# Softmax division of attention sums in their own rows, VectorE reciprocals and GpSimd products, in a macaron layer on eight cores

## The diff under test

The store now keeps all 32 rows of a head, so that each row of sums has a row with the sum of weights at the same place of a second block. Phase C loads both blocks of a unit with the rows as they are, two chunks of 128 rows x 512 tokens each (`KC` is 2). VectorE takes the reciprocals of the second block in place, GpSimd multiplies the two, ScalarE and VectorE split the product as before. The transposes of the sums and of the divided values are gone, and with them `turn0` to `turn3`, `turn_a` and the tiles `attn` and `rc`. The projection is in two stages instead of one. The letters of the orders, the places of the stages of phase C and of the tail of phase A, and the filler matmuls (`SPARE`) are set anew; fillers are issued only at places that the order has.

```diff
--- before.py
+++ after.py
@@ -149,12 +149,12 @@
 
 
 
-FIRST = ("sssmswmwsmsmmwsmmotwssmsmssmmssmsmsswss"
-         "smsmowtssmwwssmswsmsmsswssmswssmwsssmss")
-STEADY = ("msmwmsssmwtssmmossswwsssmmsswssomwsmss"
-          "smmsswtwmsssmwsmsswsmsssmsmsswssmsmwss")
-LAST = ("swsswomsssmssmwstswsswssssssw"
-        "osswssswssswsswssssswssssssws")
+FIRST = ("smsswwsmsssmmmwmmtomssmssswmmsmsmsswssm"
+         "mssoswsmswtwmssmsswssmsmswssswssmmsswss")
+STEADY = ("mmswmsssmwtssmmossswwsssmmsswssomwsmss"
+          "msmsswtwmsssmwsmsswsmsssmsmsswsmssmwss")
+LAST = ("mmsswssomswsstssssswssswwssso"
+        "wssswsssssswswswsssssssswssws")
 
 
 def step_order(plan, g):
@@ -173,22 +173,21 @@
 
 
 
-TAIL_AT = {"stats": 0, "rs": 3, "group_1": 3, "norm": 1, "turn": 5, "hi": 4, "lo": 5, "project_q0": 6,
-           "project_q1": 6, "out_q": 10, "project_k0": 9, "rotate_q": 8, "out_k": 11, "project_k1": 11,
-           "project_v0": 12, "project_v1": 14, "out_v": 14, "spread_v": 11}
+TAIL_AT = {"stats": 2, "rs": 0, "group_1": 5, "norm": 1, "turn": 5, "hi": 5, "lo": 5, "project_q0": 6,
+           "project_q1": 9, "out_q": 7, "project_k0": 9, "rotate_q": 8, "out_k": 7, "project_k1": 11,
+           "project_v0": 12, "project_v1": 14, "out_v": 8, "spread_v": 10}
 
 
 FILLERS = {2: 9, 4: 10, 5: 2}
-SPARE = {29: 4, 53: 3, 22: 6}
-
-
-N_PLACES = ({"attend0": 24, "turn0": 21, "turn1": 25, "turn2": 25, "turn3": 30, "attend1": 29, "attend2": 29,
-            "attend3": 32, "turn_a": 36, "a_hi": 36, "bias": 39, "proj": 46, "a_lo": 38, "rs": 68, "x2":
-            66, "norm": 78}, {"attend0": 70, "turn0": 71, "turn1": 71, "turn2": 71, "turn3": 71,
-            "attend1": 72, "attend2": 75, "attend3": 83, "turn_a": 84, "a_hi": 88, "bias": 95, "proj":
-            91, "a_lo": 100, "rs": 112, "x2": 109, "norm": 123})
-V_PLACES = ({"turn": 81, "hi": 86, "lo": 86, "router": 85, "logits": 86, "gates": 93, "first0": 102, "top": 101,
-            "logits_out": 107, "acc": 113, "gap": 110, "bias": 116, "gates_out": 119, "first1": 118},)
+SPARE = {16: 10, 72: 3}
+
+
+N_PLACES = ({"attend0": 21, "attend1": 26, "a_hi": 40, "bias": 44, "a_lo": 42, "rs": 61, "x2": 54, "norm": 75,
+            "proj0": 48, "proj1": 50, "share0": 21, "share1": 26}, {"attend0": 58, "attend1": 76, "a_hi":
+            93, "bias": 120, "a_lo": 91, "rs": 143, "x2": 113, "norm": 132, "proj0": 93, "proj1": 103,
+            "share0": 58, "share1": 76})
+V_PLACES = ({"turn": 83, "hi": 83, "lo": 79, "router": 87, "logits": 89, "gates": 108, "first0": 105, "top": 108,
+            "logits_out": 99, "acc": 117, "gap": 101, "bias": 114, "gates_out": 123, "first1": 128},)
 
 
 class Kernel:
@@ -205,7 +204,7 @@
         self.x1_v, self.v_v = tiled(scratch("x1", (B * S, D))), tiled(scratch("v", (B * S, D)))
         self.qs = scratch("q_split", (B, 2, DK, 2, H, S // 2))
         self.ks = scratch("k_split", (B, 2, DK, H, S))
-        self.os = scratch("o_sums", (B, GROUPS, HG, DK + 1, S))
+        self.os = scratch("o_sums", (B, GROUPS, HG, 2, DK, S))
         self.place()
         self.w, self.a, self.b, self.c = self.weights(), self.phase_a(), self.phase_b(), self.phase_c()
 
@@ -247,7 +246,6 @@
         m.GT = keep.take("GT", [P, P], FR)
         m.stats = [(keep.take(f"st{n}", [P, TILES, 6]), keep.take(f"mv{n}", [P, TILES, 2]),
                     [keep.take(f"{v}{n}", [P, TILES]) for v in ("ve", "nmean", "rs", "nb")]) for n in range(2)]
-        m.rc = keep.take("rc", [P, TILES, H])
         m.wide = keep.take("wide", [P, 2, P])
         m.eye, m.above = keep.take("eye", [P, 2, P], BF16), keep.take("above", [P, 2, P], BF16)
         m.mx = keep.take("mx", [P, 3, HG, KT // 2])
@@ -313,10 +311,7 @@
         operands(b)
         operands(b)
         c.X = [token_tiles(c0, f"Xc{h}") for h in range(2)]
-        self.sums = H * (DK + 1)
-        self.whole, self.rest = self.sums // P, self.sums % P
-        m.OT = [c0.take(f"OT{h}", [P, self.whole + 1, UNIT]) for h in range(2)]
-        m.attn = token_tiles(c0, "attn")
+        m.OT = [c0.take(f"OT{h}", [P, 2, KC, UNIT]) for h in range(2)]
         m.aT = turned_parts(c0, "aT")
         assert b.at == c0.at
         c.xn = token_tiles(c0, "xnc")
@@ -1138,12 +1133,10 @@
     def sp_store_sums(self, sp, g):
         m, s = self.mem, self.b
         sp.wait_ge(s.sums_out, 2 * g + 2)
-        to = self.os[g // GROUPS, g % GROUPS]
-        for h in range(HG):
-            sp.dma_start(to[h, 0:DK], m.O[g % 2][32 * h:32 * h + DK, :]).then_inc(s.o_stored[g % 2], 16)
-        sp.dma_start(to[:, DK], m.O[g % 2][DK:P:32, :]).then_inc(s.o_stored[g % 2], 16)
-
-    O_STORES = 16 * (HG + 1)
+        sp.dma_start(self.os[g // GROUPS, g % GROUPS].rearrange("h k d n -> (h k d) n"),
+                     m.O[g % 2][:]).then_inc(s.o_stored[g % 2], 16)
+
+    O_STORES = 16
 
     def sp_step_b(self, sp, g):
         s = self.b
@@ -1449,10 +1442,12 @@
 
     def phase_c(self):
         s = self.ffn_state("c", self.mem.c, self.mem.ps[1], self.mem.ps[0],
-                           "o_turned attn_ready a_turned a_hi a_lo proj x2_ready x1_biased")
+                           "below_ready attn_ready a_hi a_lo proj x2_ready x1_biased")
         s.x1_loaded, s.o_loaded, s.out_stored = ([self.sem(f"{n}{h}") for h in range(2)]
                                                  for n in ("x1_loaded", "o_loaded", "out_stored"))
         return s
+
+    SUM_LOADS = 16 * 2 * KC
 
     def sp_load_unit(self, sp, v):
 
@@ -1465,12 +1460,12 @@
             for n in range(2):
                 sp.wait_ge(self.a.x1_stored[n], 16 * UNITS // 2)
         if v >= 2:
-            sp.wait_ge(s.o_turned, TILES * (v - 1))
-        src = self.os[v // 2, :, :, :, v % 2 * UNIT:(v % 2 + 1) * UNIT].rearrange("g h r n -> (g h r) n")
-        sp.dma_start(m.OT[v % 2][:, 0:self.whole, :], src[0:self.whole * P].rearrange(
-            "(c p) n -> p c n", p=P)).then_inc(s.o_loaded[v % 2], 16)
-        sp.dma_start(m.OT[v % 2][0:self.rest, self.whole, :],
-                     src[self.whole * P:self.sums]).then_inc(s.o_loaded[v % 2], 16)
+            sp.wait_ge(s.a_lo, 2 * (v - 1))
+        for kind in range(2):
+            for c in range(KC):
+                src = self.os[v // 2, 2 * c:2 * c + 2, :, kind, :, v % 2 * UNIT:(v % 2 + 1) * UNIT]
+                sp.dma_start(m.OT[v % 2][:, kind, c], src.rearrange("g h d n -> (g h) d n")).then_inc(
+                    s.o_loaded[v % 2], 16)
         if v >= 2:
             sp.wait_ge(s.acc_set, 2 * v - 2)
         sp.dma_start(s.X[v % 2][:], rows(self.x1_v, v)).then_inc(s.x1_loaded[v % 2], 16)
@@ -1492,36 +1487,20 @@
 
         m, s, w = self.mem, self.c, self.w
 
-        def turn_sums(n, i):
-            if n == 0 and i == 0:
+        def proj(n, pair):
+            if n == 0 and pair == 0:
                 pe.wait_ge(self.b.maxed, ALL_GROUPS * ITEMS)
                 pe.wait_ge(self.b.m_out, 2 * ALL_GROUPS)
-            if i == 0:
-                pe.wait_ge(s.o_loaded[n % 2], 32 * (n // 2) + 32)
-            if i < 2 and n > 0:
-                pe.wait_ge(s.x2_ready, 2 * n - 1 + i)
-            if i >= 2:
-                pe.wait_ge(s.attn_ready, TILES * n + i - 1)
-            for c, r in enumerate([P] * self.whole + [self.rest]):
-                ins = pe.transpose(s.psW[:, 2 + i % 2, c * P:c * P + r], m.OT[n % 2][0:r, c, i * P:(i + 1) * P],
-                                   m.ident[0:r, 0:r])
-            ins.then_inc(s.o_turned, 1)
-
-        def turn_attn(n):
-            pe.wait_ge(s.attn_ready, TILES * n + TILES)
-            for pair in range(2):
-                self.turn(pe, s, m.attn, 2 + pair, pair, s.a_turned)
-
-        def proj(n):
+            if n > 0:
+                pe.wait_ge(s.x2_ready, 2 * n - 1 + pair)
             pe.wait_ge(s.a_hi, 2 * n + 2)
             pe.wait_ge(s.a_lo, 2 * n + 2)
-            for pair in range(2):
-                for i in range(2):
-                    t = 2 * pair + i
-                    ins = self.three(pe, s.psW[:, 2 + pair, i * D:(i + 1) * D],
-                                     lambda a, k: m.aT[a][:, k, t * P:(t + 1) * P],
-                                     lambda a, k: w.square["Wo"][a][:, k, :])
-                ins.then_inc(s.proj, 1)
+            for i in range(2):
+                t = 2 * pair + i
+                ins = self.three(pe, s.psW[:, 2 + pair, i * D:(i + 1) * D],
+                                 lambda a, k: m.aT[a][:, k, t * P:(t + 1) * P],
+                                 lambda a, k: w.square["Wo"][a][:, k, :])
+            ins.then_inc(s.proj, 1)
 
         def first(half):
 
@@ -1529,8 +1508,7 @@
             pe.wait_ge(self.b.sums_out, 2 * ALL_GROUPS)
             self.pe_experts(pe, s, 0, 0, half)
 
-        n_stages = {f"turn{i}": lambda n, i=i: turn_sums(n, i) for i in range(TILES)}
-        return ({**n_stages, "turn_a": turn_attn, "proj": proj},
+        return ({"proj0": lambda n: proj(n, 0), "proj1": lambda n: proj(n, 1)},
```

(62 more changed lines are left out.)

## The program it belongs to

```python
x = x + 0.5 * ffn(layernorm(x), Wg, We, be)
x = x + attn(layernorm(x), Wq, bq, Wk, bk, Wv, bv, Wo, bo)
x = x + 0.5 * ffn(layernorm(x), Wg, We, be)

def ffn(h, Wg, We, be):                       # 8 experts, top 2
    probs = softmax(h @ Wg)
    top_vals, top_idx = top_k(probs, 2)
    gates = top_vals / sum(top_vals)
    expert_out = einsum('th,ehd->etd', h, We) + be[:, None, :]
    return sum(gates[..., None] * expert_out[top_idx, tok, :])

def attn(h, ...):
    Q, K, V = split_heads(h @ Wq.T + bq), ...   # 16 heads of 16, rotary on Q and K
    scores = einsum('bhqd,bhkd->bhqk', Q, K) / sqrt(16), causal
    weights = softmax(scores)
    concat = merge_heads(einsum('bhqk,bhkd->bhqd', weights, V))
    return concat @ Wo.T + bo
```

## The kernel as it stood

| quantity | value |
| --- | --- |
| time, median of 3 | 532.64 us (531.52 to 534.73) |
| profiled execution | 532.36 us, span of its slowest core 530.6 us |
| spans of the cores | 525.0 to 530.6 us |
| busy over the span | TensorE 498.1 us (94%), VectorE 415.9 (78%), ScalarE 251.9 (47%), GpSimd 190.7 (36%) |
| shares of the chain that ended last | TensorE 78%, VectorE 8%, issue 4%, GpSimd 3%, DMA 3%, ScalarE 2% |
| transposes of the sums, 48 | 0.272 us each, overlapping |
| transposes of the divided values, 32 | 0.272 us each, overlapping |
| three filler matmuls at place 53 of the last group | 0.97 us |
| GpSimd, two tensors of 128x256 in f32 | 0.737 us |
| copy of the sums to SBUF by ScalarE, 128x512 | 0.603 us |

### Profiler output for the unedited kernel

One profiled execution on the slowest core, in us unless ns is written; L12 is line 12 of the kernel. 1 busy time (PEld: TensorE's weight loads), 2 busy tenths in 40 slices (PEclk: granted clock), 3 DMA queues, 4 the chain that ended last, 5 costly groups with the idle time before them and its releaser, 6 DMA issues.

```text
span 530.6 us, 9257 instructions; the slowest of 8 cores (525.0 to 530.6 us)
## 1 busy us (share of the span) xinstructions
PE 498.1 (94%) x3410; PEld 334.4 (63%) x3410; DVE 415.9 (78%) x910; ACT 251.9 (47%) x529; POOL 190.7 (36%) x256
## 2 busy tenths in 40 slices
PE   1889999999989998999999999999998899999996
PEld 1668888888866553454554545454454778788785
DVE  4798998898776996698989898987425898797864
ACT  3531452432422466587878788878567311212000
POOL 8322446083486963453131313131133032111111
PEclk9999999999999889799999999999899999999999
DMA  8810206137962857181926363615202201101010
GB/s 210 215 41 18 63 20 183 37 99 161 197 179 65 137 96 185 31 117 35 192 46 102 50 95 55 90 25 141 47 1 42 78 27 41 40 0 41 0 51 30
DMA packets 28892, 43.54 MB, mean 82 GB/s; under 512 B 4304, under 2 KB 20536, under 8 KB 28080
## 3 DMA queue, kind: packets, MB, share of 16 engines
q1 hardware_dynamic: 28464, 42.86, 37.2%
q0 software_dynamic: 384, 0.10, 0.1%
HBM read 25.58 MB, written 16.91 MB: 80 GB/s over the span
## 4 chain that ended last, share of the span: by engine, by line
PE 78%; DVE 8%; issue 4%; POOL 3%; DMA 3%; ACT 2%; SPq 1%; POOLq 0%; DVEq 0%
PE ps_upper L504 21%; PE ps_lower L504 16%; PE ps_upper L1426 13%; PE ps_upper L1407 11%; PE ps_lower L1384 7%; PE ps_lower L1391 2%; DMA Qop<-mT 2%; DVE mx L1270 2%; PE ps_upper L492 1%; PE ps_lower L492 1%; PE ps_lower L1506 1%; POOL part L925 1%; PE ps_lower L1364 1%; SPq L1133 1%; PE ps_lower L552 1%
## 5 line engine op out<-in xcount | busy, mean ns | idle before, releaser
L1270 DVE TENSOR_REDUCE mx<-ps_lower 128x2 f32<-128x1024 f32 (+3 forms) x160 | 172.4, 1115 | 36.7 <-PE ps_lower L1391 26.7
L1342 ACT ACTIVATE W<-ps_upper 128x512 f32<-128x512 f32 (+2 forms) x320 | 155.7, 561 | 50.4 <-PE ps_upper L1407 49.0
L1407 PE MATMUL ps_upper<-Qop,Kop 64*128 64x512 f32 (+2 forms) x384 | 93.5, 407 | 2.7 <-DMA Qop<-mT 2.1
L504 PE MATMUL ps_lower<-We,xTa 128*128 128x512 f32 x384 | 95.4, 403 | 0.0
L1384 PE MATMUL ps_lower<-Kop,Qop 64*128 64x512 f32 (+2 forms) x384 | 91.7, 420 | 3.8 <-DVE mx L1270 2.6
L1241 POOL TENSOR_SCALAR_AFFINE_SELECT W<-W 128x512 f32<-128x512 f32 x64 | 40.6, 635 | 147.3 <-ACT W L1342 147.2
L504 PE MATMUL ps_upper<-We,xTc 128*128 128x512 f32 x384 | 93.3, 399 | 0.0
L1426 PE MATMUL ps_upper<-W,V 128*32 128x512 f32 (+3 forms) x768 | 83.0, 512 | 0.9
L504 PEld LDWEIGHTS ps_lower<-We,xTa 128*128 128x128 f32 x384 | 72.7, 192 | 17.0 <-issue 0.2
L504 PEld LDWEIGHTS ps_upper<-We,xTc 128*128 128x128 f32 x384 | 71.6, 189 | 17.2 <-DVE oddc L655 0.3
L1407 PEld LDWEIGHTS ps_upper<-Qop,Kop 64*128 64x128 f32 x384 | 49.0, 189 | 46.9 <-ACT W L1342 37.9
(11 more groups left out here) (149 smaller groups left out, 578.4 us busy)
## 6 DMA issues: line engine op xcount, KB each, us to landing
q_split<-part SPq DMA_DIRECT2D x16, 256.0 KB, 3.1
k_split<-part SPq DMA_DIRECT2D x16, 256.0 KB, 3.9
Qop<-q_split SPq DMA_DIRECT2D x16, 256.0 KB, 6.4
Kop<-k_split SPq DMA_DIRECT2D x16, 256.0 KB, 8.1
rawE<-in_L_ffn_We_dram SPq DMA_DIRECT2D x8, 256.0 KB, 6.9
x<-acca SPq DMA_DIRECT2D x4, 512.0 KB, 4.1
v<-V SPq DMA_DIRECT2D x4, 512.0 KB, 6.0
Qop<-q_split SPq DMA_DIRECT2D x16, 128.0 KB, 7.0
```

Of the source, the lines that this page charges most:

```text
L504: ins = pe.matmul(out, stationary(a, k), moving(b, k), start=(n == 0), stop=(n == total - 1))
L1270: dve.tensor_reduce(out, scores, AX.X, ALU.max, negate=True).then_inc(s.maxed, 1)
L1342: act.activation(W, scores, ACT.Exp, scale=float(DK) ** -0.5).then_inc(s.exps, 1)
L1407: ins = pe.matmul(to, K[half_of(head), head % PAIRS, kt * P:(kt + 1) * P], Q[half_of(head), j, head % PAIRS, c:512], start=True, stop=True)
```

## On the chip

Slower: a run takes 3.8% more time than it did.

The changed kernel took 553.3 us (551.86 to 554.54). Its ratio to the kernel before is 1.0381, with a 95% interval of 1.0329 to 1.0433: slower by 3.8%, some 20 us. In the profiled execution the spans of the cores are 539.4 to 552.8 us, against 525.0 to 530.6 before.

The account below looks back on a forecast made before the run. TensorE was taken to set the pace where the change acts, with VectorE taking over in the expert stage. From 532.6 us, 5.3 us gained in last group and crossing gave 527.3, taken as 527.8 us, range 523.5 to 532.0.

Parts of the forecast that it names:

- TensorE gets back 2.7 us a unit from the transposes: Per unit of 512 tokens: removing twelve transposes of sums and eight of divided values frees 2.7 us of TensorE.
- The doubled load counts 0 with 2 us of doubt: Doubled load of sums, single store in place of five and shuffled other orders: together 0, with 2 us of doubt.
- The last group and the crossing gain 5.3 us: Last attention group and crossing: two units' transposes give 5.4 us; the crossing's chain keeps perhaps 1 us; gain about 5.3.
- A wide reciprocal takes 3.1 us: On VectorE: a reciprocal of 512 elements, at 5.8 ns an element, takes 3.1 us, 6.2 us a unit.
- The expert stage comes out at 0: Expert stage: VectorE rises from 26.66 to about 30.2 us and becomes the limit, losing TensorE's 2.7 us; gain about 0.
- The strongest way to the other side: Expert stage: four wide reciprocals each stall TensorE 2 us; crossing stays chain-bound; about 535.5 us. Chance of slower 0.10.

## Looking back

### Why the prediction was wrong

It forecast 527.8 us (523.5 to 532.0) and a faster kernel. Measured were 553.3 us, slower by 3.8%.

**The main cause.** Three costs made the kernel slower; all are told for core 0, whose span grew by 19.4 us. The wide reciprocals of units 2 and 3 cost 11.4 us in the expert stage: it took 117.3 us with them, 105.9 us with the same reciprocals over 16 columns, and 110.5 us before. The load of unit 1's attention sums, issued ahead of the last softmax maxima, cost 9.6 us in the last group: it took 34.4 us, 24.8 us with this load issued behind the maxima, and 26.2 us before. TensorE stood idle for 2.4 us, and its clock then was at 0.5 for about 20 us. The crossing took 16.7 us instead of 11.6, and 13.5 us once GpSimd's product no longer stood ahead of unit 0's rsqrt. With the load moved alone the whole kernel took 543.25 us, with the narrow reciprocals alone, which leave out the division of two units, 541.4 us, and with the product moved alone 549.4 us. With all three it took 531.38 us, a ratio of 0.9967 (0.9932 to 1.0002) to the kernel before: the loss is gone, but the forecast gain does not appear clearly.

**TensorE gets back 2.7 us a unit from the transposes: right in the expert stage, not seen elsewhere.** In the expert stage a unit took 30.8 us before and 27.8 us once the wide reciprocals were out of its way, 3.0 us less; the stage as a whole fell by 4.6 us for its two units. In the last group and the crossing 5.3 us were forecast. With the load moved and the product moved, core 0 needed 24.8 and 13.5 us for them, 38.3 together, against 37.8 before. It reached the last maxima 1.7 us earlier, so only 1.2 us of the gain are left at the first expert matmul.

**The doubled load counts 0 with 2 us of doubt: wrong, and the first failed step.** It was taken as bytes beside the path. But 2 MB of sums and 1 MB of inputs for units 0 and 1 are issued from 366.4 to 373.7 us on core 3, ahead of the last maxima, which are small and on the path. The lines of the issuing queue on core 3 are the last input of unit 1 and the last maxima, before and after.

```profile
365.60 0.89 SPq L1476 DMA_DIRECT2D Xc<-x  x1
376.87 2.68 SPq L1133 DMA_DIRECT2D Qop<-mT  x4
```

```profile
372.67 1.02 SPq L1471 DMA_DIRECT2D Xc<-x  x1
379.23 2.71 SPq L1128 DMA_DIRECT2D Qop<-mT  x4
```

Between the end of the one and the start of the other lay 10.4 us before and 5.5 us now. TensorE's wait for the maxima was 0.17 us on core 0 before and is 2.42 us now. The work put into this place is about the same, three transposes and six fillers before (0.60 and 1.66 us) and ten fillers now (2.56 us), so it is the data that are later. No run separates the doubled bytes from the larger number of transfers (eight of sums instead of four) and from the redone order, in which the last maxima follow the load sooner. The wait itself is only a small part of the cost: with ten filler matmuls in the wait, and the maxima as late as before, the stretch fell from 34.4 to 27.6 us. On core 0 6.8 us were the clock's and 2.8 us the late data's (27.6 against 24.8 with the load moved). The granted clock was 0.51 from 380 to 400 us there, and 1.00 with the fillers. The Trainium skill, TensorE: Matmul & The Clock Gate, Part 1, describes an idle engine dropping to half rate, 1.2 GHz. The trace agrees on the two levels, and the filler run shows that here the idle time, not the missing data, brought the fall.

**The last group and the crossing gain 5.3 us, as the crossing's chain takes back only 1 us: wrong.** The crossing went from 11.6 to 16.7 us. The prediction counted all reciprocals of units 0 and 1 as falling on a VectorE that is busy 8.74 of 30 us in the last group. But unit 1's two stand at places 58 and 76, in the crossing, where VectorE was busy 13.95 of 18 us, and GpSimd's order was not looked at: the product of unit 1 stood at place 58, ahead of unit 0's rsqrt at place 61, so that the rsqrt that TensorE's next work hangs on waited for unit 1's reciprocal, 3.95 us, and its product, 1.26 us. With the product alone moved behind the rsqrt, to place 62, the crossing took 13.5 us and the kernel 549.4 us. The stretch still does not reach the 11.6 us of before. TensorE's clock stayed at 0.53 from 410 to 420 us, and the transposes of the normalized unit, the router's matmuls and those with Wo took 8.7 us instead of 5.4, which is more than the 1.9 us left; that the clock is the cause of them was not tried by a run.

**A wide reciprocal takes 3.1 us: nearly right.** It took 3.34 us, against 0.69 us for a subtraction of the same size. The Trainium skill, VectorE: DVE Perf Modes, First, the fixed hardware budget, says that the reciprocal is an iterative divide with a repeat count of 8. The trace agrees in kind: it took almost five times as long as the subtraction.

**The expert stage comes out at 0: wrong.** VectorE's work grew as summed, to 30.65 us in a window of 34 us, and it took over the pace as forecast. But a unit took 33.4 us and not the 30.2 of VectorE's sum. The sum of busy time is a lower bound, and the order within the unit set the rest. The two reciprocals stand ahead of and behind the first half of tile 1's combining, and the choice of the top two experts follows the second. TensorE waits for the gates that come out of it: `PE ps_lower L607 <- DVE Gw`, 6.3 us in 2 waits from 440 to 500 us on core 3. Behind such a wait its clock falls, and twelve expert matmuls take 4.45 us instead of 2.81. With narrow reciprocals the unit took 27.8 us, 5.6 less: 3.55 us of waits and 1.6 us of slow clock are gone. Two wide reciprocals take 6.7 us of VectorE's time.

**The strongest way to the other side was named, and too small.** The prediction priced the blocked combining at 2 us for each of four wide reciprocals in the expert stage, with a crossing bound by its chain, 535.5 us in all. Those four cost 11.4 us on core 0 instead of 8, and the crossing did not only keep its length but grew by 5.1 us. What was missing altogether was TensorE's clock, which fell behind these waits, and the late maxima.

**What stays open.** Some cores lose 3 to 6 us in the group in which V is loaded: 18.3, 18.6 and 20.7 us on cores 1, 3 and 7 against 14.9 us on core 0 of the changed kernel, and 14.8 to 15.8 us in the kernel before. Part of it is won back elsewhere: the last copy of maxima came at 371.7 to 379.1 us against 372.3 to 377.7 before, some 2 us later on cores 3 and 7 and earlier on the others. Moving the 512 KB store behind the maxima did not cure it (552.46 us). Whether V's load, those of Q and K, or a neighbouring core hold them up was not tried. Nor was a kernel measured in which the reciprocals of units 0 and 1 are narrow, so how much of the crossing's loss is theirs is not known.

### What to carry to other kernels

Where a change makes a transfer larger, look for the small transfer behind it that the pacing engine needs next. The delay costs the late data and then a stretch at half clock, 2.8 and 6.8 us on core 0 here, and to issue the large transfer behind the small one gave 10 us back with one added line. Work moved to an engine with spare time is free only where nothing that the path needs stands behind it in that engine's order: look at the instructions next to it, on each engine that it waits for, and do not add up a unit's busy time alone.

### What the runs showed of the hardware

TensorE's clock fell after a wait of 2.4 us and stayed low although the engine was busy again: on core 3 it was 1.00 from 360 to 380 us, where TensorE was busy 19.4 of 20 us, and 0.50 from 390 to 400 us, where it was busy 9.74 of 10 us. Ten matmuls whose results nobody reads, put into the wait, held it at 1.00 on seven of eight cores from 380 to 400 us. The length of the wait alone does not say how long the clock stays low: after 2.4 us on core 0 it was about 20 us, after 4.0 us on core 5 under 4. Nor does it take a wait of this length. With unit 1's load moved, core 2 had no wait over 0.6 us in the last group, and its clock was 0.50 from 385 to 390 us all the same; its group took 27.6 us instead of 24.8.

VectorE's subtraction of two tensors in SBUF and GpSimd's additions were slower side by side. The view of the tile OT (ns min/median/max) has the subtraction that splits the product, on core 3 of the changed kernel:

```profile
L1566 DVE TENSOR_TENSOR aT<-OT,aT x8: 679/948/1296, 398.6 to 488.2; 128x512 fp32r<-128x512 f32 x8
```

and the timelines show two of them that run beside GpSimd's additions for 1.9 us, and two that do so for 0.1 us:

```profile
398.64 2.43 DVE L1566 TENSOR_TENSOR aT<-OT,aT 128x512 fp32r<-128x512 f32 x2 [13.87 <-ACT aT L1525]
...
421.49 1.28 DVE L1566 TENSOR_TENSOR aT<-OT,aT 128x512 fp32r<-128x512 f32 x2
```

```profile
397.28 3.24 POOL L1543 TENSOR_TENSOR Xc<-Xc,bo 128x256 f32<-128x256 f32 x4
...
418.84 2.78 POOL L1543 TENSOR_TENSOR Xc<-Xc,bo 128x256 f32<-128x256 f32 x4
```

Beside GpSimd the pair took 2.43 us instead of 1.28, and GpSimd's four additions 3.24 us instead of 2.78. The wide reciprocal, with one operand, took 3.29 to 3.35 us throughout. No run sets GpSimd apart from the other work of these moments. The Trainium skill, GPSIMD Engine Reference, Specifications, says that GpSimd shares its SBUF interfaces with VectorE and contends with instructions that have two SBUF inputs. The trace agrees: 2.43 us against 1.28.
